# A two-layer graph kernel: the value projection made once per node, the low half of the probabilities on VectorE, the adjacency flipped by ScalarE

**Trace summary.** How to read it: one execution, slowest core, us unless ns; L and a number is a source line. 1 busy time by engine, 2 the same in 40 slices (tenths; PEclk the granted TensorE clock), 3 DMA queues, 4 the chain that set the end, 5 groups by cost and what they waited for, 6 DMA issues and landing times.

```text
span 1294.8 us, 20924 instructions
## 1 busy us (share of the span) xinstructions
PE 1153.8 (89%) x6801; PEld 702.2 (54%) x6801; DVE 1181.1 (91%) x1701; ACT 648.0 (50%) x903; POOL 534.3 (41%) x419
## 2 busy tenths in 40 slices
PE   0668697987979899979999999999999999989988
PEld 0324253533535355436666666666666656656776
DVE  8998989999999973999999989989989989999894
ACT  5755452636355322225555555555555555455495
POOL 5424433527253320014444434434434434444386
PEclk9979898989989899999999999999999999999999
DMA  9965261634525020210000200100100100100101
GB/s 227 226 172 131 82 138 57 162 79 115 134 93 129 33 62 28 66 49 25 26 26 20 61 19 24 57 16 24 57 16 24 57 16 24 57 25 17 42 1 49
DMA packets 86366, 86.32 MB, mean 67 GB/s; under 512 B 3873, under 2 KB 78898, under 8 KB 86322
## 3 DMA queue, kind: packets, MB, share of 16 engines
q1 hardware_dynamic: 86322, 85.75, 25.3%
HBM read 68.96 MB, written 12.58 MB: 63 GB/s over the span
## 4 chain that ended last, share of the span: by engine, by line
PE 57%; DVE 23%; issue 13%; ACT 2%; DMA 2%; POOL 2%; DVEq 1%; SPq 0%; POOLq 0%; ACTq 0%
PE banks L1273 18%; PE banks L791 8%; PE banks L1285 7%; PE banks L1289 7%; PE banks L1287 7%; DVE small L558 6%; DVE small L1081 4%; DVE small L510 4%; PE banks L821 3%; PE banks L831 3%; PE banks L1319 2%; POOL small L1028 1%; DVE small L1107 1%; DMA adj_pair<-in_adj 1%; DVE adj_pair L1057 1%
## 5 line engine op out<-in xcount | busy, mean ns | idle before, releaser
L1028 POOL TENSOR_TENSOR small<-small 128x512 f16<-128x512 f32 x256 | 330.7, 1297 | 414.8 <-ACT small L1202 398.0
L1273 PE MATMUL banks<-small,h2t 128*128 128x512 f16 x1536 | 369.7, 380 | 19.9 <-DVE big L1069 17.8
L1196 ACT ACTIVATE small<-small,exp_bias,exp_scale 128x512 f32<-128x512 f32 x256 | 207.5, 811 | 266.8 <-DVE small L1107 266.8
L791 PE MATMUL banks<-small,big 128*128 128x512 f16 x1024 | 259.1, 409 | 64.0 <-DVE small L558 62.0
L1285 PE MATMUL banks<-v_hi,small 128*128 128x257 f16 x1024 | 280.7, 274 | 4.2 <-ACT rows_c L1210 3.6
L1289 PE MATMUL banks<-v_hi,small 128*128 128x257 f16 x1024 | 280.4, 274 | 0.0
L1287 PE MATMUL banks<-v_lo,small 128*128 128x256 f16 x1024 | 280.0, 273 | 0.0
L1081 DVE TENSOR_TENSOR small<-small,big 128x512 f32<-128x512 f32 x248 | 269.3, 1086 | 0.5
L1273 PEld LDWEIGHTS banks<-small,h2t 128*128 128x128 f16 x1536 | 147.9, 98 | 169.7 <-DVE big L1069 31.7
L1107 DVE TENSOR_TENSOR small<-big,small 128x512 f32<-128x512 f32 x256 | 230.3, 910 | 3.1 <-DVE small L1100 3.0
L558 DVE SCALAR_TENSOR_TENSOR small<-small,j_col,big 128x512 f16<-128x512 f32 x256 | 209.2, 877 | 16.5 <-ACT small L677 13.5
(11 more groups left out here) (126 smaller groups left out, 887.6 us busy)
## 6 DMA issues: line engine op xcount, KB each, us to landing
adj_pair<-in_adj SPq DMA_DIRECT2D x32, 512.0 KB, 3.5
big<-in_adj SPq DMA_DIRECT2D x32, 512.0 KB, 9.2
adj_pair<-in_adj SPq DMA_DIRECT2D x64, 256.0 KB, 2.7
h2t<-in_x SPq DMA_DIRECT2D x8, 512.0 KB, 10.0
h_scratch<-big SPq DMA_DIRECT2D x8, 512.0 KB, 7.3
small<-h_scratch SPq DMA_DIRECT2D x8, 512.0 KB, 11.8
rows_a<-in_x SPq DMA_DIRECT2D x8, 512.0 KB, 4.7
x_scratch<-rows_b SPq DMA_DIRECT2D x8, 512.0 KB, 3.2
```

The costliest lines, as they stand in the source:

```text
L791: last = nc.tensor.matmul(res_ps[:, h, :], h_j[:, k, s, h * P:(h + 1) * P], st[:, k % ST_RING, :], start=(k == 0 and s == 0), stop=False)
L1028: nc.gpsimd.tensor_tensor(p_lo[:, slot, :], p_32[:, slot, :], p_hi[:, slot, :], ALU.subtract)\
L1196: nc.scalar.activation(p_32[:, slot, :], p_32[:, slot, :], ACT.Exp, bias=exp_bias[:, :], scale=exp_scale[:, :])\
L1273: last = nc.tensor.matmul(qk_ps[k % QK_RING][:, :], h2t[:, h, s, k * P:(k + 1) * P], t_q[:, h, u, :], start=(n == 0), stop=(n == 5))
```

**Timings so far.**

| | before |
|---|---|
| time, median of 3 runs | 1298.82 us (1297.85 to 1298.91) |
| span of the profiled execution | 1294.8 us |
| TensorE matmul busy | 1153.8 us (89%) |
| VectorE busy | 1181.1 us (91%) |
| ScalarE busy | 648.0 us (50%) |
| GpSimd busy | 534.3 us (41%) |

**Reference program.**

```python
# layer 0 (h = relu(layernorm(x)))
_, idx = top_k(adj, 16)                  # the first 16 neighbours of each row
hidden = h + sum(h[idx], axis=1) / 16
x = x + relu(hidden @ W1 + b1) @ W2 + b2
# layer 1 (h = relu(layernorm(x)))
q, k, v = h @ Wq.T, h @ Wk.T, h @ Wv.T
scores = where(adj.T, q @ k.T, -1e30)
attn = where(adj.T, softmax(scores, axis=1), 0)
x = x + attn @ v
```

**Change tried.**

`v_hi` and `v_lo` now hold the projected values. The value weights are scaled and split in two halves (`wv_sp`) in chunk 0 of layer 0. TensorE makes the values of the chunk before inside the gather loop, after tiles 26 and 28 (24 matmuls of 256 columns per chunk); ScalarE copies the high half, VectorE the low half, at its tiles 29 and 31. The stores to `v_hi` and `v_lo` by DMA go, and so do the transposes, copies and f32 products in layer 1. There the low half of the probabilities moves from GpSimd to VectorE, the flip of the adjacency from VectorE to ScalarE (for all but the first chunk), the addition of the residual from VectorE to GpSimd (for all but the last chunk). The values' scale goes into the sum's reciprocal. The last chunk of values is made in the warm-up of layer 1 (`VAL_AT`, `VAL_LOW_AT`).

```diff
+VALUES_AT = [26, 28]
+VALUES_LOW_AT = [29, 31]
...
     # layer 0, sync
-        def store_values(c):
-            sp.dma_start(v_hi[:, bass.ds(c * TC, TC), 0:D], h2_st[:, 0, :, :]).then_inc(v_stored, 16)
-            sp.dma_start(v_lo[:, bass.ds(c * TC, TC), :], h2_st[:, 1, :, :]).then_inc(v_stored, 16)
...
     # layer 0, vector
+        def value_low(c, half, ps=v_ps):
+            dve.wait_ge(v_hi_done, 2 * c + half + 1)
+            at = bass.ds(c * TC + 2 * half, 2)
+            nc.vector.scalar_tensor_tensor(v_lo[:, at, :], ps, 1.0 / H_SCALE, v_hi[:, at, 0:D],
+                                           ALU.mult, ALU.subtract).then_inc(v_lo_done, 1)
...
+                if not first and k in VALUES_LOW_AT:
+                    value_low(c - 1, VALUES_LOW_AT.index(k))
...
+            nc.vector.tensor_scalar(wv_sp[:, :, 0, :], wvt, a_abs[:, 3:4], None, ALU.mult)
...
+            nc.vector.scalar_tensor_tensor(wv_sp[:, :, 1, :], wvt, a_abs[:, 3:4], wv_sp[:, :, 0, :],
+                                           ALU.mult, ALU.subtract)
...
     # layer 0, scalar
+        def value_high(c, half, ps=v_ps):
+            act.wait_ge(v_done, 2 * c + half + 1)
+            nc.scalar.activation(v_hi[:, bass.ds(c * TC + 2 * half, 2), 0:D], ps, ACT.Copy, scale=1.0 / H_SCALE)\
+                .then_inc(v_hi_done, 1)
...
                 copy_h2t(c - 1)
+                for half in range(2):
+                    value_high(c - 1, half)
             mlp_in(c)
...
     # layer 0, tensor
+            if not (isinstance(c, int) and c < 2):
+                pe.wait_ge(v_hi_done, 2 * (c - 1))
+                pe.wait_ge(v_lo_done, 2 * (c - 1))
...
+        def values_of(c, half, ps=v_ps):
+            if half == 0:
+                pe.wait_ge(h2_copied, DH * (c + 1))
+            if not (isinstance(c, int) and c == 0 and half == 0) and ps is v_ps:
+                pe.wait_ge(v_hi_done, 2 * c + half)
+                pe.wait_ge(v_lo_done, 2 * c + half)
+            for t in range(2):
+                n = 0
+                for h in range(DH):
+                    for s, u in ((0, 0), (0, 1), (1, 0)):
+                        last = nc.tensor.matmul(ps[:, t, :], h2t[:, h, s, bass.ds(c * CH + (half * 2 + t) * P, P)],
+                                                wv_sp[:, h, u, :], start=(n == 0), stop=(n == 5))
+                        n += 1
+            last.then_inc(v_done, 1)
...
                     transpose_h2(c - 1, [TR_H2_AT.index(k)])
+                if k in VALUES_AT:
+                    values_of(c - 1, VALUES_AT.index(k))
...
     # layer 1
+    VAL_AT, VAL_LOW_AT = [28, 30], [30, 31]
-    TR_AT = [4, 8, 12, 16]
-    PROJ_AT = [6, 10, 14, 18]
+    FLIP_AT = [4 * n - 3 for n in range(1, LOADS)]
+    NEXT_FLIP_AT = 29
...
     # layer 1, gpsimd
-            nc.gpsimd.tensor_tensor(p_lo[:, slot, :], p_32[:, slot, :], p_hi[:, slot, :], ALU.subtract)\
-                .then_inc(p_lo_done, 1)
+        def add_x2(c):
+            pool.wait_ge(x2_loaded, 16 * (c + 1))
+            if not is0(c):
+                pool.wait_ge(out_stored, 16 * c)
+            for t in range(TC):
+                pool.wait_ge(o_ready, TC * c + t + 1)
+                nc.gpsimd.tensor_tensor(o_out[:, t, :], o_n[:, t, :], x2_in[:, t, :], ALU.add).then_inc(out_ready, 1)
...
     # layer 1, vector
+        def low(c, k):
+            slot = k % X_RING
+            dve.wait_ge(p_hi_done, KT * c + k + 1)
+            if not (is0(c) and k < X_RING):
+                dve.wait_ge(pv_done, KT * c + k - X_RING + 1)
+            nc.vector.tensor_tensor(p_lo[:, slot, :], p_32[:, slot, :], p_hi[:, slot, :], ALU.subtract)\
+                .then_inc(p_lo_done, 1)
...
                 if more:
                     running_max(c + 1, k)
+                low(c, k)
...
     # layer 1, scalar
+        def flip(c, n):
+            act.wait_ge(adj_loaded[n % 2], 16 * (LOADS // 2 * c + n // 2 + 1))
+            act.wait_ge(masked, KT * c + KL * (n - 1))
+            nc.scalar.activation(not_adj[:, n % 2, :, :], adj_m[:, n % 2, :, :], ACT.Copy, bias=1.0, scale=-1.0)\
+                .then_inc(flipped, 1)
...
                 exps(c, k)
+                if more and k in FLIP_AT:
+                    flip(c + 1, FLIP_AT.index(k) + 1)
+                if more2 and k == NEXT_FLIP_AT:
+                    flip(c + 2, 0)
...
     # layer 1, tensor
-        def transpose_o(c, t, bank=m_ps[1]):
-        def project(c, t, bank=m_ps[1]):
...
```

More of the change, by code:

```diff
@@ L125, in __init__ @@
         self.exp_scale = self.sb("exp_scale", [P, 1], F32)
-        self.wvt = self.sb("wvt", [P, DH, D], F32)
+        self.wv_sp = self.sb("wv_sp", [P, DH, 2, D], F16)
+        self.a_abs = self.sb("a_abs", [P, 4], F32)
+        self.v_scale = self.a_abs[:, 3:4]
         self.big = self.sb("big", [P, self.BIG], U8)
@@ L219, in layer0 @@
     j_int = hid_t[:, 1, 0:KT].bitcast(I32)
-    a_abs = sb("a_abs", [P, 4], F32)
-    sc = sb("sc", [1, 4], F32)
+    a_abs = mem.a_abs
+    sc = sb("sc", [1, 6], F32)
+    wvt = h32[:, 0:DH, :]
     res_ps = mem.banks[:, 0:2, :]
@@ L229, in layer0 @@
     wvt_ps = mem.banks[:, 3, :].rearrange("p (h d) -> p h d", h=DH)
-    m_ps = mem.banks[:, 4, 0:P + 1]
+    m_ps = mem.banks[:, 4, 0:2 * P + 2]
+    v_ps = mem.banks[:, 6, :].rearrange("p (t d) -> p t d", t=2)
     b2_ps = mem.banks[:, 5, 0:D]
@@ L253, in layer0 @@
     ln2_ready, h2_relu, h2_hi, h2_lo = sem("ln2_ready"), sem("h2_relu"), sem("h2_hi"), sem("h2_lo")
-    h2_tr, h2_copied, v_stored = sem("h2_tr"), sem("h2_copied"), sem("v_stored")
+    h2_tr, h2_copied = sem("h2_tr"), sem("h2_copied")
+    v_done, v_hi_done, v_lo_done = mem.v_sems
     def rows(t, c):
@@ L610, in setup_max @@
             dve.wait_ge(a_copied, 1)
+            dve.wait_ge(qkv_loaded, 48)
+            nc.vector.tensor_reduce(out=a_abs[:, 1:2], in_=wv_sb, axis=AX.XY, op=ALU.max,
+                                    apply_absolute_value=True)
             nc.vector.tensor_reduce(out=a_abs[:, 0:1], in_=a_f, axis=AX.XY, op=ALU.max,
@@ L616, in setup_scale @@
             dve.wait_ge(row_done, 1)
[L617 to L620, removed]
+            setup.then(nc.vector.tensor_reduce(out=sc[0:1, 0:2], in_=m_ps[0:1, 0:2 * P].rearrange("p (w n) -> p w n", w=2),
+                                               axis=AX.X, op=ALU.max))
+            setup.then(nc.vector.tensor_scalar(sc[0:1, 0:2], sc[0:1, 0:2], 2.0 ** -40, 1.0 / 128, ALU.max, ALU.mult))
+            setup.then(nc.vector.reciprocal(sc[0:1, 2:4], sc[0:1, 0:2]))
+            nc.vector.tensor_single_scalar(sc[0:1, 4:6].bitcast(U32), sc[0:1, 2:4].bitcast(U32), 0x7F800000,
                                            ALU.bitwise_and).then_inc(scale_ready, 1)
@@ L625, in setup_split @@
             dve.wait_ge(bc_done, 1)
-            setup.then(nc.vector.tensor_copy(a_abs[:, 2:3], m_ps[:, P:P + 1]))
-            setup.then(nc.vector.tensor_single_scalar(a_abs[:, 3:4], a_abs[:, 2:3], H_SCALE, ALU.mult))
-            setup.then(nc.vector.reciprocal(exp_scale[:, :], a_abs[:, 3:4]))
+            dve.wait_ge(wvt_copied, 1)
+            setup.then(nc.vector.tensor_copy(a_abs[:, 2:4], m_ps[:, 2 * P:2 * P + 2]))
+            setup.then(nc.vector.tensor_single_scalar(a_abs[:, 0:1], a_abs[:, 2:3], H_SCALE, ALU.mult))
+            nc.vector.tensor_scalar(wv_sp[:, :, 0, :], wvt, a_abs[:, 3:4], None, ALU.mult)
+            setup.then(nc.vector.reciprocal(exp_scale[:, :], a_abs[:, 0:1]))
             setup.then(nc.vector.tensor_scalar(a_sp[:, :, 0, :], a_f, a_abs[:, 2:3], None, ALU.mult))
+            nc.vector.scalar_tensor_tensor(wv_sp[:, :, 1, :], wvt, a_abs[:, 3:4], wv_sp[:, :, 0, :],
+                                           ALU.mult, ALU.subtract)
             nc.vector.scalar_tensor_tensor(a_sp[:, :, 1, :], a_f, a_abs[:, 2:3], a_sp[:, :, 0, :],
@@ L653, in vector, with last_low @@
         chunk(NC - 1, more=False)
-        return (lambda: ln2_stats(NC - 1)), (lambda: ln2_scale(NC - 1))
+        def last_low(half, ps):
+            value_low(NC - 1, half, ps)
+        return (lambda: ln2_stats(NC - 1)), (lambda: ln2_scale(NC - 1)), last_low
     def scalar(act):
@@ L763, in scalar, with last_high @@
         chunk(NC - 1, more=False)
-        return [lambda step=step: step(NC - 1) for step in (mlp_relu, ln2_std, ln2_rows, copy_h2t)]
+        def last_high(half, ps):
+            value_high(NC - 1, half, ps)
+        return [lambda step=step: step(NC - 1) for step in (mlp_relu, ln2_std, ln2_rows, copy_h2t)] + [last_high]
     def tensor(pe):
@@ L893, in tensor @@
                 pe.wait_ge(max_ready, 1)
-                nc.tensor.transpose(m_ps[0:1, 0:P], a_abs[:, 0:1], ident[:, :]).then_inc(row_done, 1)
+                nc.tensor.transpose(m_ps[0:1, 0:P], a_abs[:, 0:1], ident[:, :])
+                nc.tensor.transpose(m_ps[0:1, P:2 * P], a_abs[:, 1:2], ident[:, :]).then_inc(row_done, 1)
             if k == 24:
                 pe.wait_ge(scale_ready, 1)
```

(109 more changed lines are left out.)

37 lines of the change are left out of this document (11 added, 26 removed).

**Predicted.** TensorE was taken to carry the first layer's chain from last scan to thresholds, with VectorE now waiting on it, and to pace the second layer; 1299 + 42 - 34 = 1307 us, range 1284 to 1326.

**Effect.** New time over old: 1.0205, so slower.

The changed kernel takes 1324.66 us (median of 4 runs, 1323.85 to 1325.98), the kernel before 1298.87 us beside it (1297.85 to 1300.29): ratio 1.0205, 95% interval 1.0188 to 1.0222. It is 26 us slower, where 8 us slower was forecast; the time lies at the upper end of the range of 1284 to 1326 us.

The account below looks back on a forecast made before the run.

Parts of the forecast that it names:

- VectorE's wait for the values inside the first layer's loop: First layer, tiles 29 and 31: VectorE waits for values TensorE makes only after tiles 26 and 28, reaching thresholds 8 us later.
- The first layer's size per chunk: First layer: 8 us later less 2 us of slack, 6 us lost in each of six chunks, 36 us.
- 6 us for all the rest: Chunk 0's setup, chunk 7 and the second layer's warm-up together add 6 us.
- TensorE's products, 2.6 us per chunk: First layer, gather loop: 24 new matmuls of 256 columns take 2.6 us per chunk on TensorE.
- TensorE, 4.5 us shorter, "then sets the pace": Second layer's loop: TensorE loses four projections and transposes, 4.5 us, and bounds it; 4 to 5 us off each 94 us chunk.
- The low half on VectorE as relief from contention: Second layer: the low half costs VectorE some 0.6 us per tile and pays off GpSimd's contention (0.69 us alone, 1.65 beside it).
- The flip on ScalarE: Second layer: the flip leaves VectorE too, which with the low half's move drops to about 85 to 89 us per chunk.
- The tail: End of the second layer: 4 us off, where transposing, copying and projecting go.

Follow-up runs that it names:

- one product: Changed kernel with the first layer's low halves taken late, values made only from high by high, 8 matmuls per chunk instead of 24: 1288.98 us, ratio 0.9938.

**Why the prediction was right in direction and short in size.**

The forecast was 1307 us: 42 us lost in the first layer and warm-up, 34 us won in the second. Measured were 1324.66 us, against 1298.87 before. By the two traces, whose spans lie 28.6 us apart, 50.4 us were lost and 21.8 us won. So of the 20.6 us by which the traces' balance is worse than the forecast's, 12.2 are gains that did not come in the second layer and 8.4 are losses beyond the forecast in the first layer and the warm-up.

**Main cause: VectorE's wait for the values inside the first layer's loop.** That was foreseen and holds. VectorE is put to take the low half of the values at its tiles 29 and 31, while TensorE makes them after its own tiles 26 and 28, and VectorE runs ahead of TensorE. VectorE stood 5.82 and 1.41 us there in one chunk, 28.7 us in four, and thresholds and transposes of the next chunk (8 us), which it had done in TensorE's shadow, came behind the wait. The chunk went from 56.8 us on the mean of five to 64.8. With the two low halves taken after the thresholds and after the transposes, nothing else altered, the kernel took 1298.07 us, 26.6 us less and 0.1% above the kernel before beside it. That is a balance: the first layer was still 20.2 us longer than before, and the second layer's gain paid for it.

**The first layer's size per chunk.** Forecast were 6 us: VectorE ready for the next chunk's thresholds 8 us later, less the 2 us that it used to wait for ScalarE's copy of them. This subtraction came out: in one chunk, counted from the residual addition before, it began the thresholds 8.6 us later and its first selection 6.6 us later. What failed is that nothing was counted behind it. The period grew by 8.0 us on the mean, and 1.7 us of that chunk's 8.3 lie behind the first selection, where VectorE now stands 1.61 us before its third scan for adjacency by DMA, and before didn't; over four chunks such waits are 4.2 us, where they were 0.6. The transfers that fill the DMA engines there, four adjacency blocks released by the transposes, were issued 2.6 us ahead of the first scan, before 4.7 us ahead of it. With the low halves taken late they were issued 5.1 us ahead and the wait was gone. That these transfers cause the wait is read from the times; it was not tested by itself. The forecast also counted six such chunks and 6 us for all the rest, 42 us; measured were five times 8.0 and 10.2 us for the rest, 50.4 us.

**TensorE's products, 2.6 us per chunk.** Forecast was 0.108 us for each of 24; the two groups of 12 took 1.31 and 1.50 us on the chain, 2.8 us, so this was nearly right. With the wait out of the way, dropping 16 of the 24 matmuls per chunk gave back 9.1 us of time.

**The second layer's loop: TensorE, 4.5 us shorter, "then sets the pace", and 4 to 5 us come off each chunk, near 30 us in all.** This is the step that failed most. TensorE did lose what was forecast (92.6 us busy per chunk before, 88.4 after), but in the steady loop the period fell only from 95.2 to between 93.5 and 94.6 us, and six periods gave 9.4 us in all. VectorE stood 3.07 to 3.35 us without a named releaser each time its loop jumped back, four times in all, and TensorE waited for VectorE's masks 20.0 us in four chunks instead of 9.6. With VectorE's loop written out these stretches were gone and the kernel took 1315.22 us, 9.4 us less. The forecast costed operations and had no term for the loop's own instructions. In the Trainium skill, "Runtime: NRT & Kernel Launch", section "Instruction fetch mechanics", an engine prefetches its instructions in sequence, and a taken branch to a place outside its small window has to fetch it first. The trace agrees: the instruction queue's packets rise from 19 to 40, fall to 27 with the loop written out, and to 19 with the low half on GpSimd, where VectorE's loop body is 32 instructions shorter. That the fetch itself fills the 3 us is read from this; no row shows it.

**The low half on VectorE as relief from contention.** The forecast's cost was right (0.694 us against "some 0.6") and so was that contention goes (1086 to 702 ns, 910 to 689 ns). But the low half cost 694 ns and brought back 605 ns, so it was no gain: 85.7 us of VectorE's time per chunk with the low half on GpSimd, 84.8 to 85.2 us with it on VectorE. With it back on GpSimd the kernel took 1315.84 us, 8.8 us less than as changed and as much as with VectorE's loop written out (1315.22 us). The stretches at the jump were gone there too, the six loop periods were 6.8 us shorter still, and the last two chunks and the tail 6 us longer. So apart from the jump the move was even. The page "SBUF — State Buffer" of the Trainium skill, section "SBUF: two separate sides", says that of a VectorE operation with two SBUF inputs and a GpSimd operation that reads SBUF the one that starts first holds their shared port for its whole instruction. The trace agrees: the running maximum took 0.69 us alone and 1.65 us when a GpSimd subtraction of 1.23 us had begun 0.12 us ahead of it. In this loop moving the GpSimd work onto VectorE only returned what the contention took.

**The flip on ScalarE** takes 6.7 us of operations per chunk off VectorE. Made alone on the kernel before it gave 1301.59 us, 0.3% slower: VectorE's busy time per chunk fell only from 90.3 to 86.3 us, it then stood 19.2 us in four chunks for TensorE's scores, and TensorE 9.2 us for ScalarE's copies. By itself it is no source of gain. Whether the gain from the dropped projection would have come without it was not run.

**The tail.** 4 us were forecast for it; the last two chunks and the tail together gave 12.4 us, of which 6 are due to the low half on VectorE, since with the low half put back on GpSimd they took 157.3 us against 151.2. So the forecast for the end was too small, while that for the loop was too large. That the two misses partly cancel is luck.

**What to carry to other kernels.**

When an engine that runs ahead is given an operation on a result of the engine that it feeds, count not the operation (0.69 us here) but how far ahead it was: everything behind the operation moves by that much. Put it behind independent work of the same engine; here two lines moved by a few instructions were worth 26.6 us of 1324.66. And when a loop's body grows, look at the first instruction behind its jump: four idle stretches of 3 us with no releaser there were worth 9.4 us here, as much as six periods of the second layer had gained.

**What the runs showed of the hardware that was not expected.**

A VectorE loop body of 144 recorded instructions left 3.06 to 3.35 us idle at each jump back (in the changed kernel, with the low halves late and with one product), bodies of 112, 116 and 125 left 0.61 to 0.63 us, and the same chunks written out in a row left none to speak of (0.04 us between the copy's end at 982.87 and the next start at 982.91). Where between 125 and 144 the step lies, and whether it goes by the body's length alone, was not tried.

TensorE's granted clock fell to half behind idle stretches of a few microseconds in the first layer: after 3.96 us without a matmul in the changed kernel, 8 gather matmuls took 3.60 us, where 8 took 1.89 us at full clock.
